# Transposed inputs, expert folds on TensorE and deeper rings in an attention-plus-experts kernel

### Which function is being tuned?

```python
Wm_attn = W_attn + (lora_attn_A @ lora_attn_B).reshape(W_attn.shape)
xa = jnp.einsum('btc,dc->btd', x, Wm_attn)
xa = (xa - xa.mean(axis=(0, 1))) * jax.lax.rsqrt(xa.var(axis=(0, 1)) + EPS) * bn_gamma + bn_beta
q, k, v = jnp.split(xa, 3, axis=-1)
att = causal_softmax(q @ k.T * scale)
y = (att @ v) @ W_proj.T @ (W_proj + lora_proj).T
x = _layernorm(x + y)
...
topw, topi = jax.lax.top_k(softmax(_ln(xf) @ router_w.T + router_b), 2)
h = gelu((_ln(xf) * ls + lb) @ W1.T + B1)       # for each expert
out = sum of the two chosen experts' (h @ W2.T + B2), weighted
x = _layernorm(x + out)
```

### Which lines change?

The host hands over x, the weights and small parameters also in transposed layouts, so that TensorE transposes neither x nor expert weights; x is loaded twice, by rows and by columns. The experts' layer-norm scale and bias are folded by one matmul per expert with a matrix that ScalarE builds, and b1 is added by a second matmul of three bfloat16 parts. Three experts are folded ahead of attention, five in its first five steps. Seven matmuls on zeros run ahead of the Gram sum. In the expert tiles rings of 2 to 4 buffers become rings of 6 to 8, two tiles are transposed together and copied at once, and the first layer runs 3, the second 6 and the eviction 7 tiles behind the turn. Twenty batches instead of eighteen are finished beside group two, beginning 12 instead of 7 tiles into it.

```diff
-            for e in range(E):
-                load_w1(e)
+            def load_columns(c):
+                here = slice(c * XT_B * T, (c + 1) * XT_B * T)
+                sp.dma_start(xT[:, here], x_t[:, here]).then_inc(s_xt[c], 16)
...
             for e in range(E):
+                sp.dma_start(w1r[:, e], w1_t[:, e]).then_inc(s_w1[e], 16)
+                if e + 1 in (W1_FIRST, E - 2):
+                    load_columns(int(e >= W1_FIRST))
+            for c in range(2, NB // XT_B):
+                load_columns(c)
+            for e in range(E):
-                sp.dma_start(w2n[:, e, :], w2[e]).then_inc(s_w2, 16)
+                sp.dma_start(w2T[:, e], w2_t[:, e]).then_inc(s_w2, 16)
...
+            pe.wait_ge(s_warm, 1)
+            for n in range(N_WARM):
+                mm(bank[6][:, 0:P], warm[:], warm[:], start=True, stop=True)
...
-            ROUND_AFTER_CHUNK = {4: 0, 6: 1, 9: 2, 12: 3}
+            ROUND_AFTER_CHUNK = {4: 0, 9: 1}
+            def fold_w1(e):
+                pe.wait_ge(s_w1[e], 16)
+                if e == 0:
+                    pe.wait_ge(s_fl, 1)
+                    pe.wait_ge(s_b1s, 1)
+                wait(pe, s_wc, e if e > W1_FIRST else e - W1_FIRST + 1)
+                mm(fold_bank(e)[:], fold_l[:, e, :], w1r[:, e], start=True, stop=False)
+                mm(fold_bank(e)[:], pick_b[:, e, :], b1s[:], start=False, stop=True).then_inc(s_wt, 1)
...
-                if X_STEP <= k < W_STEP:
-                    transpose_chunk(EARLY_X + k - X_STEP)
-                elif W_STEP <= k < W_STEP + 2 * E:
-                    transpose_weights(k - W_STEP)
+                if k + W1_FIRST < E:
+                    fold_w1(k + W1_FIRST)
...
-            v.wait_ge(s_ls, 48)
-            op(v.tensor_tensor(ld_bc[:], ld_bc[:], ls_bc[:], ALU.subtract))
...
-                if 0 <= k - FOLD_STEP < 3 * (E - 1):
-                    fold_expert(1 + (k - FOLD_STEP) // 3, (k - FOLD_STEP) % 3)
...
-        XR, YR = 4, 16
+        W1_LAG, W2_LAG, EVICT_LAG = 3, 6, 7
+        XR, GR, WR, HSR, YR, IR = 8, 6, 6, 6, 16, 32
...
+            def turn(p):
+                pe.wait_ge(s_xn, 2 * p + 2)
+                wait(pe, s_gts, p - 1)
+                for k in (2 * p, 2 * p + 1):
+                    tr(bank[p % 2][:, k % 2 * P:(k % 2 + 1) * P], xg[:, k % XR, 0:P], ident[:]).then_inc(s_gt, 1)
...
+            for k in range(NTILE + W2_LAG):
+                if k < NTILE and k % 2 == 0:
+                    turn(k // 2)
+                if 0 <= k - W1_LAG < NTILE:
+                    first_layer(k - W1_LAG)
+                if k == NTILE0 + W2_LAG:
+                    pe.wait_ge(s_tab, 2)
+                if k >= W2_LAG:
+                    second_layer(k - W2_LAG)
...
-        LAG = 7
-        FIN = 18
+        LAG = 12
+        FIN = 20
```

More of the change, by code:

```diff
@@ L183, in build, with taker, take @@
         s_x = [sem(f"s_x{c}") for c in range(NCH)]
-        s_one, s_tr, s_ev, s_gram = sem("s_one"), sem("s_tr"), sem("s_ev"), sem("s_gram")
+        XT_B = 4
+        s_xt = [sem(f"s_xt{c}") for c in range(NB // XT_B)]
+        s_one, s_gram, s_warm = sem("s_one"), sem("s_gram"), sem("s_warm")
         x_chunks = x.rearrange("b t c -> (b t) c").rearrange("(n j p) c -> n p j c", j=CH, p=P)
[L188 to L196, removed]
+        wide_s, low_s = sb("wide_s", wide.shape), sb("low_s", low.shape)
+        def taker(tile):
+            at = [0]
+            def take(n):
+                at[0] += n
+                return tile[:, at[0] - n:at[0]]
+            return take
+        take = taker(wide_s)
+        waT, wp, wpT, rwT, lsT, ldT = take(3 * P), take(P), take(P), take(E), take(E), take(E)
+        gb = take(6).rearrange("p (n a) -> p n a", n=2)
+        rls, rlb = take(1), take(1)
+        take = taker(low_s)
+        aB, aAT, pB, pAT = take(3 * P), take(P), take(P), take(P)
+        rb = sb("rb", [1, E])
         wmT = sb("wmT", [P, 3 * P])
@@ L222, in build, with fold_bank @@
         r_bias = sb("r_bias", [P, E])
[L225 to L247, removed]
+        w1r = sb("w1r", [P, E, H])
+        dl = sb("dl", [P, E])
+        fold_l = sb("fold_l", [P, E, P])
+        b1f = sb("b1f", [P, H])
+        b1p = sb("b1p", [P, H], BF16)
+        b1s = sb("b1s", [P, H], BF16)
+        own = sb("own", [P, E])
+        warm = sb("warm", [P, P])
+        pick_b = sb("pick_b", [P, E, P], BF16)
+        W1_FIRST = 3
+        def fold_bank(e):
+            return bank[(6, 4, 5)[e] if e < W1_FIRST else 6]
         s_w1 = [sem(f"s_w1_{e}") for e in range(E)]
-        s_w2, s_ls, s_w1p, s_wt, s_wc = [sem(n) for n in ("s_w2", "s_ls", "s_w1p", "s_wt", "s_wc")]
+        s_w2, s_wt, s_wc, s_dl, s_fl, s_b1s = [sem(n) for n in ("s_w2", "s_wt", "s_wc", "s_dl", "s_fl", "s_b1s")]
         U = 4
@@ L318, in build, with banks_of_tiles, hidden, result @@
         s_padd = [sem("s_padd0"), sem("s_padd1")]
-        XR, YR = 4, 16
+        W1_LAG, W2_LAG, EVICT_LAG = 3, 6, 7
+        XR, GR, WR, HSR, YR, IR = 8, 6, 6, 6, 16, 32
+        XN_AHEAD = 4
         xg = late([P, XR, W])
[L322 to L327, removed]
+        xgT = sb("xgT", [P, GR, P])
+        w1c = late([P, WR, H])
+        hs = late([P, HSR, HC, P])
+        in_w1r = carver(w1r[:].rearrange("p e h -> p (e h)"))
+        ysb = in_w1r([P, YR, P])
+        yrow = sb("yrow", [P, IR], I32)
+        WIDER = 16
+        def banks_of_tiles(narrow, wide):
+            of = [wide[j % len(wide)] if j >= WIDER else narrow[j % len(narrow)] for j in range(NTILE)]
+            return of, [max([i for i in range(max(j - 4, 0), j) if of[i] == of[j]], default=-1) for j in range(NTILE)]
+        h_bank, h_last = banks_of_tiles((2, 3), (2, 3, 6))
+        y_bank, y_last = banks_of_tiles((4, 5), (4, 5, 7))
+        def hidden(j):
+            return bank[h_bank[j]][:]
+        def result(j):
+            return bank[y_bank[j]][:, 0:P]
         s_xg = [sem(f"s_xg{i}") for i in range(XR)]
@@ L334, in build @@
             "s_gt", "s_gts", "s_w1s", "s_h", "s_hs", "s_yy", "s_ys")]
-        LAG = 7
-        FIN = 18
-        assert LAG + 2 * FIN + 2 <= NTILE - NTILE0 and FIN <= NB0
-        yb = late([P, U, TPB, 2, P])
+        LAG = 12
+        FIN = 20
+        assert LAG + 2 * FIN + 2 < NTILE - NTILE0 and FIN <= NB0
+        yb = in_w1r([P, U, TPB, 2, P])
         st7, mv7 = sb("st7", [P, 2, TPB, 6]), sb("mv7", [P, U, TPB, 2])
@@ L469, in _ @@
             pg = Progress(pool, s_pool)
+            pool.memset(warm[:], 0.0).then_inc(s_warm, 1)
             pool.memset(x_all[:, :, FIRST:FIRST + 1], 1.0).then_inc(s_one, 1)
@@ L600, in fold_round @@
                 if r == 0:
-                    pe.wait_ge(s_const, 1)
[L602 to L616, removed]
+                    pe.wait_ge(s_small, 16 * N_SMALL)
+                    for a in range(3):
+                        mm(bank[4][:, a * P:(a + 1) * P], aB[:, a * P:(a + 1) * P], aAT, start=True, stop=True)
+                    last = mm(bank[2][:, 0:P], pB, pAT, start=True, stop=True)
+                else:
+                    pe.wait_ge(s_const, 1)
+                    mm(bank[2][:, P:2 * P], wp, wpmT[:], start=True, stop=True)
+                    mm(bank[2][:, 2 * P:3 * P], wpmT[:], wp, start=True, stop=True)
+                    mm(bank[2][:, 3 * P:3 * P + E], rls_bc[:], rwT, start=True, stop=True)
+                    mm(bank[2][:, 3 * P + E:3 * P + 2 * E], rlb_bc[:], rwT, start=True, stop=False)
                     mm(bank[2][:, 3 * P + E:3 * P + 2 * E], ones[0:1, :], rb[:], start=False, stop=True)
@@ L620, in fold_round @@
                 last.then_inc(s_fold_pe, 1)
-            ROUND_AFTER_CHUNK = {4: 0, 6: 1, 9: 2, 12: 3}
[L624 to L644, removed]
+            ROUND_AFTER_CHUNK = {4: 0, 9: 1}
[7 more added lines that the diff above has]
+                mm(fold_bank(e)[:], pick_b[:, e, :], b1s[:], start=False, stop=True).then_inc(s_wt, 1)
             for c in range(NCH):
                 pe.wait_ge(s_x[c], 16)
+                if c == 0:
+                    pe.wait_ge(s_one, 1)
                 for t in range(CH):
@@ L663, in _ @@
             last.then_inc(s_proj, 1)
-            for c in range(2, 9):
-                transpose_chunk(c)
+            mm(bank[2][:, 3 * P + 2 * E:3 * P + 3 * E], wp2[:], wvvT[:, 0:E], start=True, stop=True).then_inc(s_wr, 1)
+            for e in range(W1_FIRST):
+                fold_w1(e)
             pe.wait_ge(s_qk, 1)
@@ new lines, in _, with first_layer @@
+            pe.wait_ge(s_w2, 16 * E)
+            def turn(p):
[3 more added lines that the diff above has]
+                    tr(bank[p % 2][:, k % 2 * P:(k % 2 + 1) * P], xg[:, k % XR, 0:P], ident[:]).then_inc(s_gt, 1)
+            def first_layer(j):
+                pe.wait_ge(s_gts, j // 2 + 1)
+                pe.wait_ge(s_w1s, j + 1)
+                wait(pe, s_hs, h_last[j] + 1)
+                if j == WIDER:
+                    pe.wait_ge(s_tab, 2)
+                for h in range(HC):
```

(126 more changed lines are left out.)

231 lines of the change are left out of this document (75 added, 156 removed).

### Where does the old version spend its time?

The page is one execution under the profiler, slowest core; times in us unless marked ns, Lnnn a source line. Parts: engine busy times, 40 slices in busy tenths (PEclk is TensorE's granted clock), DMA queues, the critical chain, the costliest instruction groups (busy, mean ns, idle before and its releaser), DMA issues.

```text
span 483.7 us, 15137 instructions
## 1 busy us (share of the span) xinstructions
PE 426.8 (88%) x3652; PEld 409.0 (85%) x3652; DVE 285.9 (59%) x1617; ACT 364.4 (75%) x934; POOL 304.0 (63%) x361
## 2 busy tenths in 40 slices
PE   6979999999898599999999999999999999996000
PEld 6978999999787599999999999999999999996000
DVE  0257999999889534333333333533388788732781
ACT  1047888888778677887888888888789899985792
POOL 5000377777777337777777777777666666666581
PEclk9999999999999599999999999999999999999555
DMA  9992011111221223343333333333466666341771
GB/s 216 309 381 51 19 58 53 51 58 52 75 80 58 69 57 85 92 110 95 100 91 85 93 89 90 89 92 87 121 164 165 167 169 170 102 114 47 186 206 43
DMA packets 66049, 53.70 MB, mean 111 GB/s; under 512 B 11986, under 2 KB 59218, under 8 KB 65970
## 3 DMA queue, kind: packets, MB, share of 16 engines
q1 hardware_dynamic: 53136, 33.27, 26.7%
q0 software_dynamic: 8640, 17.97, 11.2%
q10 hardware_dynamic: 4194, 1.53, 1.3%
HBM read 28.43 MB, written 24.31 MB: 109 GB/s over the span
## 4 chain that ended last, share of the span: by engine, by line
PE 79%; DMA 7%; DVE 5%; SPq 2%; ACT 2%; issue 2%; ACTq 0%; POOL 0%; POOLq 0%; DVEq 0%
PE bank L803 27%; PE bank L813 25%; PE bank L705 4%; PE bank L796 4%; PE bank L763 3%; PE bank L691 3%; DMA ld_bc<-L_ffn_expert_ln_bias 2%; DMA xT<-ybuf 2%; PE bank L752 2%; SPq L383 2%; PE bank L642 2%; PE bank L765 1%; PE bank L764 1%; PE bank L714 1%; PE bank L715 1%
## 5 line engine op out<-in xcount | busy, mean ns | idle before, releaser
L549 POOL DMA_INDIRECT ybuf<-xT,yrow x142 | 137.6, 969 | 76.1 <-issue 33.4
L538 POOL DMA_INDIRECT queue<-x_all,pos_i x128 | 124.5, 973 | 52.8 <-issue 34.1
L803 PE MATMUL bank<-xT 128*128 128x128 f32 x1136 | 153.5, 279 | 0.3 <-ACT xT L835 0.3
L813 PE MATMUL bank<-w2T,xT 128*128 x1136 | 150.9, 276 | 0.0
L803 PEld LDWEIGHTS bank<-xT 128*128 128x128 f32 x1136 | 139.7, 194 | 1.9 <-ACT xT L835 0.6
L813 PEld LDWEIGHTS bank<-w2T,xT 128*128 128x128 f32 x1136 | 139.1, 193 | 0.1
L835 ACT ACTIVATE xT<-w1T,zero_col 128x512 f32 x142 | 102.4, 721 | 36.0 <-issue 30.4
L1268 DVE TENSOR_TENSOR xT<-bank,b_bc 128x128 f32<-128x128 f32 x142 | 41.4, 291 | 126.1 <-PE bank L813 119.4
L948 ACT ACTIVATE xT<-bank 128x512 f32<-128x512 f32 x142 | 82.1, 578 | 3.3 <-PE bank L803 3.3
L1275 DVE TENSOR_SCALAR xT<-xT 128x128 f32<-128x128 f32 x142 | 53.6, 377 | 14.7 <-DMA xT<-queue 14.1
L835 ACT ACTIVATE xT<-bank,one_col 128x128 f32<-128x128 f32 x142 | 51.8, 365 | 9.9 <-PE bank L796 5.3
(11 more groups left out here) (220 smaller groups left out, 695.5 us busy)
## 6 DMA issues: line engine op xcount, KB each, us to landing
xT<-queue SPq DMA_DIRECT2D x142, 66.0 KB
xT<-ybuf SPq DMA_DIRECT2D x32, 256.0 KB, 3.0
x_all<-L_attn_x SPq DMA_DIRECT2D x16, 256.0 KB, 6.1
w_rows<-L_ffn_w SPq DMA_DIRECT2D x16, 256.0 KB, 8.7
out<-x_all SPq DMA_DIRECT2D x32, 128.0 KB
ybuf<-xT,yrow POOLq DMA_INDIRECT x142, 2.6
queue<-x_all,pos_i POOLq DMA_INDIRECT x128, 2.4
queue<-pad_rows SPq DMA_DIRECT2D x2, 528.0 KB, 12.9
```

The source lines that it names most:

```text
L538: pool.indirect_dma_start(out=queues[b >= NB0], out_offset=bass.IndirectOffsetOnAxis(pos_i[:, b, t, c:c + 1], 0), in_=x_all[:, b * TPB + t ...
L549: pool.indirect_dma_start(out=ybuf, out_offset=bass.IndirectOffsetOnAxis(yrow[:, q:q + 1], 0), in_=ysb[:, q, :], in_offset=None).then_inc( ...
L803: last = mm(bank[2 + s][:, h * P:(h + 1) * P], w1c[:, (q - 1) % XR, h * P:(h + 1) * P], xgT[:, s, :], start=True, stop=True)
L813: last = mm(bank[4 + s][:, 0:P], hs[:, s, h, :], w2T[:, bass.ds(e, 1), h, :].rearrange("p a d -> p (a d)"), start=(h == 0), stop=(h == HC ...
```

### How fast was the old version?

| what | value |
|---|---|
| time, 3 runs | 487.77 us median (481.91 to 488.01) |
| profiled execution | 485.46 us, span 483.7 us |
| TensorE busy | 426.8 us (88%) |
| ScalarE / GpSimd / VectorE busy | 364.4 / 304.0 / 285.9 us |
| mean granted TensorE clock | 0.944 |
| first attention matmul | 36.86 us |
| first expert transpose, last expert matmul ends | 162.84 us, 440.6 us |
| first load of results after group two | 448.30 us |

### What was predicted before the run?

GpSimd's row scatter and then TensorE were taken to set the end before the tail. 485.5 - 4.5 (first scatter) - 4 (expert tiles) - 2 (tail) = 475, said as 476 us; range 467 to 485.

### What happened to the run time?

The kernel now needs 1.3% more time.

The changed kernel takes 491.17 us (median of 36 runs, 486.22 to 494.04) against 487.06 us (median of 36, 480.17 to 489.92): slower by less than 2%, the ratio being 1.0127 with a 95% interval of 1.0104 to 1.0149. Runs of one kernel lie up to 10 us apart, and the ratio goes by runs within 1.5% of a kernel's fastest, which leaves out 17 of the 36 before, so it is higher than the quotient of the medians, 1.0084. The profiled execution after took 490.17 us with a span of 488.4 us; before it was 485.46 and 483.7 us, so the two traces differ by 4.7 us, and these can be placed.

The account below looks back on a forecast made before the run.

Parts of the forecast that it names:

- the tail: After the expert tiles: last twelve batches still wait for the last results; two batches finished earlier free ring places and ScalarE, 2 us.
- within 2%: Outcome class for the whole kernel, chance 0.39; faster by over 2% had 0.57, slower by over 2% 0.04.
- the one on the expert tiles: Expert tiles: TensorE-bound at 0.112 us per pass, 17 passes per tile kept, deep rings gain nothing there; 4 us taken altogether.
- what bounds the front: Before the experts: group one's tiles wait for 80 GpSimd row scatters, 1.28 us apart, so only an earlier first scatter counts.
- the size of the front: First scatter: starts near 50.5 us, 4.5 us gained, with attention starting some 8 us earlier.
- The folds in the first steps: First attention steps: folding five experts there takes back about 3 us of the earlier attention start.
- The pad rows: Ahead of the first scatter: pads land behind all loads, 10 us later than 40.6 us, holding it to near 50.5 us.
- the start of the expert tiles: First expert tiles: their slow start stays, perhaps 1 us less.
- group two: Stretch that finishes batches: 1091 passes would need 121.9 us of the 125, so 3 us won.
- path to "slower": Extra load holds pads past 60 us, scatters start 6 us late, tensor work restarts at half clock: about 492 us.

### Why was the prediction wrong?

The forecast was 476 us, faster by 2%: 4.5 us from an earlier first scatter, 4 us in the expert tiles, 2 us in the tail. Measured were 491.17 us against 487.06, ratio 1.0127 (1.0104 to 1.0149). In the two traces the expert tiles began 1.9 us earlier, took 4.1 us longer up to the last matmul, and 2.5 us more went behind it. The forecast left 0.39 for "within 2%", which is what came.

**The main cause.** The step that failed is the one on the expert tiles: it counted the deeper rings and longer lags as free. They are not, because each engine and queue works in a fixed order and stands at the first wait in it that is not met. TensorE's first tiles lost 3.9 us to a stop for the last attention step. Two waits of the load queue around the border of the two groups cost 33 passes of TensorE (0.112 us each), 3.7 us. The longer drain cost 2.0 us at the last scatters. Against that stand 1.0 us won in the steady tiles (9 passes more from 175 to 310 us, where the forecast expected nothing) and 2.7 us in the stretch where batches are finished. With the front's 1.9 us and 0.6 us in the tail this comes to 4.6 of the 4.7 us between the two traces.

Three edits show it, all of which keep the loads, the rings, the pairs and the lags between the layers. With the five folds made five steps later the kernel took 487.99 us, with the last attention step at the fifth expert tile instead of the third 488.66 us, with finishing begun four tiles later over 18 batches instead of 20 485.96 us (ratios 1.0031, 1.0021 and 0.9994). Together they took 480.14 us, ratio 0.9865 (0.9818 to 0.9912). The drain was not tested by itself.

**Right: what bounds the front.** The forecast said that the experts start when GpSimd's 80 row scatters are through, so that only an earlier first scatter counts. With the folds moved later the first scatter came 3.07 us earlier and the first expert transpose 3.15 us; in all seven kernels with the change the second follows the first by 106.7 to 107.0 us.

**Wrong: the size of the front.** 4.5 us were said for the first scatter; it came 0.94 us earlier (53.96 for 54.90 us). The first attention matmul did start 7.2 us earlier (29.62 for 36.86 us, 8 were said). The folds in the first steps were put at 3 us, about rightly: with them moved the scatter came 3.1 us earlier. But by subtraction another 7.24 - 0.94 - 3.07 = 3.2 us went in the first steps themselves, which the forecast put at nothing. There TensorE stands 2.10 us for VectorE, which still splits the batch-norm constant, and then goes on at the lower clock (1.06 us for two passes that take 0.59 us in later steps); no run tests this part alone. Both sizes come from single executions, and the first scatter lay between 52.94 and 55.51 us in the five profiled kernels with the same front. The pad rows, said to hold the scatter until 50.5 us behind the extra 4 MB of loads, had landed by 47.5 us and held nothing; in part this is because 27 to 40 us moved 399 GB/s, and the sum had taken the old 313. They would have come next: with the folds moved later the scatter started only 2.7 us behind them.

**Wrong: the start of the expert tiles.** "The slow start stays, perhaps 1 us less" was the part that failed first: it came out 3.9 us longer. VectorE now normalises seven row blocks (four before) ahead of its late attention step; those blocks arrive about 1.1 us apart, and TensorE, with one first layer done, stops 2.21 us for that step and goes on at the lower clock. Both kernels had VectorE's input ready at the same time, 167.5 and 167.6 us, although the new one had begun 3.1 us earlier. With the step moved to the fifth tile the first 40 passes took 8.9 us instead of 12.8, at the same depth of rings. The idle time ahead of the first tile, 10.6 us for 4.1 before, was not the cost: with the step moved it was 9.3 us, and with the folds moved it was 5.4 us and the 40 passes still took 12.0. The granted clock was 0.54 from 155 to 175 us and 1.00 from 250 to 310 us. The Trainium skill (TensorE: Matmul & The Clock Gate, "What's actually happening") says that the throttled clock is the default and that activity releases it; this trace agrees, the first eight passes of a layer behind the idle time taking 1.92 us and later ones 1.06.

**Wrong: group two.** 3 us were said to be won there. The finishing stretch did win 2.7 us (544 passes from 370 to 430 us for 520), but the stretch before it, from 310 to 370 us, lost 33 passes, 27 of them from 340 us on. SyncE issues all loads in one order: twelve tiles into group two this queue waits for the last result of group one, and no further row block is issued meanwhile. With results leaving four tiles later (eviction 7 tiles behind the turn instead of 3) and the loads running further ahead (8 blocks instead of 4), that wait grew from 3.2 to 9.7 us. VectorE then waits 7.06 us for rows ahead of its next eviction, and TensorE stops. The other 6 passes went where the load queue waits 8.6 us, ahead of the first rows of group two, for scatters that stand behind late results in GpSimd's order. Over the seven kernels with the change the passes of 310 to 340 us fall as that wait grows: 272 at 5.9 us, 264 to 267 at 8.4 to 8.6, 256 to 259 at 9.6 to 9.8. With 18 batches finished in either case, beginning four tiles later took the wait from 9.5 to 2.1 us and the passes of 340 to 370 us from 234 to 271; the median went from 488.61 to 485.96 us. The Trainium skill (DMA: Bandwidth & Descriptors, "Anatomy of one DMA — SWDGE (gpsimd) path") says, in its account of GpSimd's DMAs, that any semaphore wait stands on the issuing sequencer ahead of dispatch and not in the DMA engines; for the loads that SyncE issues here the trace agrees, the load queue's own 9.7 us being that wait.

**Wrong: the tail.** Two batches more beside group two were to give 2 us. Behind the last scatter the tail stayed the same, 37.85 us before and 38.41 after: its loads still wait for the last results. With 18 batches instead of 20, and nothing else changed, it was 38.58 us, so the two batches are worth nothing there. That kernel was faster in all, 488.61 us for 491.17; 1.3 us of that show in the trace as an earlier last scatter, 0.9 us may be the session (beside it the kernel before took 486.15 us, beside the changed kernel 487.06), and the rest was not found.

**Not seen: the drain.** The forecast has no term for it. With the second layer six tiles behind the turn, the last four second layers come in a row at 0.9 us each, and GpSimd needs 1.26 us for each result. The last scatter ends 4.4 us behind the last matmul instead of 2.45. With lags of 4 and 5 tiles for the second layer and the eviction it was 2.8 us, but the finishing stretch then fell to 516 passes: depth gives and takes, and the kernel took 487.82 us, ratio 1.0058 (1.0015 to 1.0101).

Of the forecast's path to "slower" (pads beyond 60 us, a longer gap at the lower clock, 492 us) only the longer gap came, and it was not what cost the time. That 492 lies near the 491.17 measured is luck.

### What carries over to other kernels?

When a change lengthens the distance between producer and consumer, list for every engine and every queue what stands behind each wait in its fixed order: a load queue that must also wait for results, or a vector engine that prepares seven tiles ahead of a step that another engine needs at tile three, turns depth into a stop. Deep rings close gaps only where such waits are moved as far as the rings are deep, and they must be paid once more in the drain. Sum up a change first at the stage that releases the next one, here one scatter every 1.26 us, and price everything that sits ahead of its first item.

### What did the hardware show that was not expected?

Seven matmuls on zeros ahead of the Gram sum did not always bring the full clock: in the changed kernel 32 passes of that sum took 3.84 us, in the kernel with the three edits the same part took 5.48 us. There the Gram sum ended 1.7 us and the first scatter started 2.7 us later than with the late folds alone. One execution's profile can hide a gain of this size; the medians and ratios decide.

Nearly all scatters of GpSimd went on at 1.26 us each (0.96 us busy, 0.30 us to the next) while they ran back to back, in every kernel.
